# Grouped attention: heads of two key groups in one unit, tiles side by side, normalisation on GpSimd

### What is the reference?

```python
B, S, D = x.shape                                  # 2, 256, 512
h = _rms(x, ln_w)
q = (h @ wq).reshape(B, S, 32, 64)
k = (h @ wk).reshape(B, S, 8, 64)
v = (h @ wv).reshape(B, S, 8, 64)
q, k = _rope(q, k)
k = jnp.repeat(k, 4, axis=2); v = jnp.repeat(v, 4, axis=2)
scores = jnp.einsum('bhqd,bkhd->bhqk', q, k) / 8
scores = jnp.where(causal, scores, -1e30)
attn = jax.nn.softmax(scores, -1)
o = jnp.einsum('bhqk,bkhd->bqhd', attn, v).reshape(B, S, 2048)
x = x + o @ wo
```

### What was edited?

A unit now holds two heads of two neighbouring key groups. The query weights are put in that order on the host, keys are transposed into `ga_kT` without zeros, and `ga_kbd` with its memset is gone. Each head's scores are a 64-row matmul of its own (rows 0 to 63 and 64 to 127), each head's values a 64-column tile of its own. The two heads' scores go to different banks of three. GpSimd multiplies by the reciprocals. Two of three copies of the transposes move to VectorE. Probabilities have three buffers, transposed ones four, and the transposes two pairs of banks; transposes run two units, and values three units, behind the first step of the loop.

```diff
@@ gpsimd
+            for n in range(N):
+                pool.wait_ge(recip_ready, n + 1)
+                for t, (at, w) in enumerate(((0, S), (S, P))):
+                    p = r.p[:, n % 3, :, at:at + w]
+                    last = pool.tensor_tensor(p, p, spread(r.recip[:, n % 2, 2 * t:2 * t + 2], 2, w), ALU.mult)
+                last.then_inc(probs_ready, 1)
@@ vector
-            dve.memset(r.kbd[:, :], 0.0).then_inc(zeroed, 1)
...
-                dve.tensor_tensor(r.s[:, n % 2, :], ps[:, 2 * (n % 2):2 * (n % 2) + 2, :].rearrange("p a b -> p (a b)")[:, 0:W1 + W0],
-                                  r.mask[:, :], ALU.add).then_inc(masked_done, 1)
+                for e in range(2):
+                    dve.tensor_tensor(r.s[:, n % 2, e, :], ps[:, (2 * n + e) % 3, 0:W], r.mask[:, :], ALU.add).then_inc(masked_done, 1)
...
-                own.mark(dve.reciprocal(r.recip[:, :], r.sums[:, n % 2, :]))
-                own.wait(dve)
-                dve.tensor_tensor(p1, p1, spread(r.recip[:, 0:2], 2, S), ALU.mult)
-                dve.tensor_tensor(p0, p0, spread(r.recip[:, 2:4], 2, P), ALU.mult).then_inc(probs_ready, 1)
+                dve.reciprocal(r.recip[:, n % 2, :], r.sums[:, n % 2, :]).then_inc(recip_ready, 1)
...
+            for n in range(N + 3):
+                if valid(n - 3) and not on_act(n - 3):
+                    columns(n - 3)
+                if valid(n):
+                    mask_and_max(n)
+                if valid(n - 1):
+                    invert_sums(n - 1)
@@ scalar
-                act.activation(r.oT[rows, chunk:chunk + 2, b * S:(b + 1) * S],
-                               ps[rows, 6 + n % 2, :].rearrange("p (e t) -> p e t", e=2), ACT.Copy).then_inc(oT_ready, 1)
+                act.activation(r.oT[:, hp, b * S:(b + 1) * S], ps[:, 7, 0:S], ACT.Copy).then_inc(oT_ready, 1)
...
+            for n in range(N + 3):
+                if valid(n):
+                    exponent(n)
+                if valid(n - 2) and on_act(n - 2):
+                    columns(n - 2)
+                if valid(n - 3):
+                    store_heads(n - 3)
@@ tensor
-                for k in range(FKV if c < 0 else GP):
-                    last = pe.transpose(ps[:, bank + k // 4, (k % 4) * P:(k % 4 + 1) * P], r.roped[:, n % 2, k * P:(k + 1) * P], m.ident[:, :])
+                for k in range(GP):
+                    last = pe.transpose(ps[:, 4 + n % 4, k * P:(k + 1) * P], r.roped[:, n % 2, k * P:(k + 1) * P], m.ident[:, :])
...
-                pe.matmul(ps[:, 2 * (n % 2), :], r.qT[:, hp, b * S + P:b * S + 2 * P], k_both, start=True, stop=True)
-                pe.matmul(ps[:, 2 * (n % 2) + 1, 0:W0].rearrange("p (e k) -> p e k", e=2), r.qT[:, hp, b * S:b * S + P],
-                          k_both.rearrange("p (e k) -> p e k", e=2)[:, :, 0:P], start=True, stop=True).then_inc(scores_done, 1)
+                for q0, k1, at in ((P, S, 0), (0, P, S)):
+                    for e in range(2):
+                        rows = slice(FD * e, FD * e + FD)
+                        last = pe.matmul(ps[:, (2 * n + e) % 3, at:at + k1], r.qT[rows, hp, b * S + q0:b * S + q0 + P],
+                                         r.kT[rows, hp // FG, b * S:b * S + k1], start=True, stop=True)
...
+                for e in range(2):
+                    rows, g = slice(FD * e, FD * e + FD), 2 * (hp // FG) + e
+                    pe.matmul(ps[rows, 7, 0:S], r.v[:, 2 * b, g * FD:(g + 1) * FD], r.pT[:, n % 4, e * S:(e + 1) * S],
+                              start=True, stop=False, tile_position=(0, FD * e), skip_group_check=True)
+                for e in range(2):
+                    rows, g = slice(FD * e, FD * e + FD), 2 * (hp // FG) + e
+                    last = pe.matmul(ps[rows, 7, P:S], r.v[:, 2 * b + 1, g * FD:(g + 1) * FD], r.pT[:, n % 4, 2 * S + e * P:2 * S + (e + 1) * P],
+                                     start=False, stop=True, tile_position=(0, FD * e), skip_group_check=True)
...
             scores(0)
-            scores(1)
-            for n in range(len(units)):
-                if n + 2 < len(units):
-                    scores(n + 2)
-                if n >= 1:
-                    weigh_values(n - 1)
-                transposes(n)
+            for n in range(N + 3):
+                if valid(n + 1):
+                    scores(n + 1)
+                if valid(n - 2):
+                    transposes(n - 2)
+                if valid(n - 3):
+                    weigh_values(n - 3)
```

More of the change, by code:

```diff
@@ L750, in gqa_block @@
     v_in_psum, v_ready, proj_in_psum, rot_done = sem("ga_v_in_psum"), sem("ga_v_ready"), sem("ga_proj_in_psum"), sem("ga_rot_done")
-    roped, roT_in_psum, roT_ready, zeroed = sem("ga_roped"), sem("ga_roT_in_psum"), sem("ga_roT_ready"), sem("ga_zeroed")
+    roped, roT_in_psum, roT_ready = sem("ga_roped"), sem("ga_roT_in_psum"), sem("ga_roT_ready")
     scores_done, masked_done, exp_done = sem("ga_scores_done"), sem("ga_masked_done"), sem("ga_exp_done")
@@ L755, in gqa_block @@
     x1_added, negmax_done = sem("ga_x1_added"), sem("ga_negmax_done")
+    recip_ready, pT_by_act = sem("ga_recip_ready"), sem("ga_pT_by_act")
     NQ = FH * FD // E
@@ L760, in gqa_block @@
     units = [(b, hp) for b in range(B) for hp in range(FH // 2)]
-    W1, W0 = 2 * S, 2 * P
+    N = len(units)
+    W = S + P
+    on_act = lambda n: n % 3 == 2
+    by_act = lambda n: sum(on_act(k) for k in range(n + 1))
+    valid = lambda n: 0 <= n < N
     with nc.Block(no_gpsimd_drain=True) as block:
@@ L783, in _ @@
                 a, b = r.ropeA[:, n % 2, :], r.ropeB[:, n % 2, :]
[L784 to L792, removed]
+                pool.tensor_tensor(r.roped[:, n % 2, :], a, b, ALU.add).then_inc(roped, 1)
+            for n in range(N):
[4 more added lines that the diff above has]
+                last.then_inc(probs_ready, 1)
         @block.vector
@@ L828, in mask_and_max @@
                     dve.wait_ge(exp_done, n - 1)
-                s1 = r.s[:, n % 2, 0:W1].rearrange("p (e k) -> p e k", e=2)
-                s0 = r.s[:, n % 2, W1:W1 + W0].rearrange("p (e k) -> p e k", e=2)
-                dve.tensor_tensor(r.s[:, n % 2, :], ps[:, 2 * (n % 2):2 * (n % 2) + 2, :].rearrange("p a b -> p (a b)")[:, 0:W1 + W0],
-                                  r.mask[:, :], ALU.add).then_inc(masked_done, 1)
-                dve.wait_ge(masked_done, n + 1)
-                dve.tensor_reduce(r.negmax[:, n % 2, 0:2], s1, AX.X, ALU.max, negate=True)
@@ L835, in mask_and_max @@
-                dve.tensor_reduce(r.negmax[:, n % 2, 2:4], s0, AX.X, ALU.max, negate=True).then_inc(negmax_done, 1)
-            def normalise(n):
-                dve.wait_ge(exp_done, n + 1)
-                if n >= 1:
-                    dve.wait_ge(probs_ready, n)
-                own.mark(dve.reciprocal(r.recip[:, :], r.sums[:, n % 2, :]))
-                own.wait(dve)
-                p1 = r.p[:, n % 2, 0:W1].rearrange("p (e k) -> p e k", e=2)
-                p0 = r.p[:, n % 2, W1:W1 + W0].rearrange("p (e k) -> p e k", e=2)
-                dve.tensor_tensor(p1, p1, spread(r.recip[:, 0:2], 2, S), ALU.mult)
-                dve.tensor_tensor(p0, p0, spread(r.recip[:, 2:4], 2, P), ALU.mult).then_inc(probs_ready, 1)
@@ L848, in _ @@
-            mask_and_max(0)
-            for n in range(len(units)):
-                if n + 1 < len(units):
-                    mask_and_max(n + 1)
-                normalise(n)
+                for e in range(2):
+                    dve.tensor_tensor(r.s[:, n % 2, e, :], ps[:, (2 * n + e) % 3, 0:W], r.mask[:, :], ALU.add).then_inc(masked_done, 1)
+                dve.wait_ge(masked_done, 2 * n + 2)
+                dve.tensor_reduce(r.negmax[:, n % 2, 0:2], r.s[:, n % 2, :, 0:S], AX.X, ALU.max, negate=True)
@@ new lines, in mask_and_max, with invert_sums, columns @@
+                dve.tensor_reduce(r.negmax[:, n % 2, 2:4], r.s[:, n % 2, :, S:W], AX.X, ALU.max, negate=True).then_inc(negmax_done, 1)
+            def invert_sums(n):
+                dve.wait_ge(exp_done, n + 1)
+                if n >= 2:
+                    dve.wait_ge(probs_ready, n - 1)
+                dve.reciprocal(r.recip[:, n % 2, :], r.sums[:, n % 2, :]).then_inc(recip_ready, 1)
+            def columns(n):
+                dve.wait_ge(pT_in_psum, n + 1)
+                if n >= 4:
+                    dve.wait_ge(av_done, n - 3)
+                bank = 3 + 2 * (n % 2)
+                dve.tensor_copy(r.pT[:, n % 4, :], ps[:, bank:bank + 2, :].rearrange("p a b -> p (a b)")[:, 0:2 * W]).then_inc(pT_ready, 1)
@@ L864, in _ @@
                 act.activation(r.v[:, i, :], ps[:, 4 + i, :], ACT.Copy).then_inc(v_ready, 1)
-            act.wait_ge(zeroed, 1)
             for n, (i, c) in enumerate(ropes):
@@ L868, in _ @@
                 act.wait_ge(roT_in_psum, n + 1)
[L869 to L877, removed]
+                to, scale = (r.kT[:, :, i * P:(i + 1) * P], 1.0) if c < 0 else (r.qT[:, c * GP:(c + 1) * GP, i * P:(i + 1) * P], FD ** -0.5)
```

(106 more changed lines are left out.)

### Where does the old version spend its time?

How to read it: one execution, slowest core, us unless ns; L and a number is a source line. 1 busy time by engine, 2 the same in 40 slices (tenths; PEclk the granted TensorE clock), 3 DMA queues, 4 the chain that set the end, 5 groups by cost and what they waited for, 6 DMA issues and landing times. The chain is left out here.

```text
span 1653.2 us, 36665 instructions
## 1 busy us (share of the span) xinstructions
PE 1521.7 (92%) x14882; PEld 885.2 (54%) x14882; DVE 1025.4 (62%) x1792; ACT 1042.3 (63%) x1624; POOL 698.9 (42%) x313
## 2 busy tenths in 40 slices
PE   4899999999999999999969878989998789999996
PEld 2455555555555555555434534544443777888875
DVE  5655555555555555555542644358830799999895
ACT  3688888888888888888821521248931455665553
POOL 1455555555555555555500312320001244567775
PEclk8999999999999999999989578999999699999998
DMA  3111111113211111111040001000011488989995
GB/s 127 52 46 46 42 45 46 46 45 140 73 46 46 41 44 46 46 46 40 8 166 0 1 20 82 0 1 1 1 52 43 178 289 310 335 298 315 320 312 151
DMA packets 35878, 163.28 MB, mean 99 GB/s; under 512 B 4480, under 2 KB 4864, under 8 KB 26368
## 3 DMA queue, kind: packets, MB, share of 16 engines
q1 hardware_dynamic: 26928, 105.63, 18.4%
q0 software_dynamic: 8784, 55.32, 11.0%
HBM read 151.49 MB, written 9.44 MB: 97 GB/s over the span
## 5 line engine op out<-in xcount | busy, mean ns | idle before, releaser
L359 POOL TENSOR_TENSOR krstd<-kvar,neg_half 128x16 f32<-128x16 f32 x128 | 417.9, 3265 | 392.8 <-DVE kvar L374 392.8
L338 ACT ACTIVATE probs<-ps 128x1024 f32<-128x1024 f32 x512 | 495.8, 1025 | 123.9 <-PE ps L467 123.9
L482 PE MATMUL ps<-probs,v 128*17 128x256 f32 x4096 | 245.7, 380 | 0.0
L441 PE MATMUL ps<-w_hi,ctx_hi 128*128 128x512 f16 x512 | 195.3, 381 | 5.3 <-DVE ctx_lo L365 2.8
L443 PE MATMUL ps<-w_hi,ctx_lo 128*128 128x512 f16 x512 | 194.0, 379 | 0.0
L442 PE MATMUL ps<-w_lo,ctx_hi 128*128 128x512 f16 x512 | 194.0, 379 | 0.0
L1380 PE MATMUL ps<-mo_blockT,mo_w_hi 128*128 128x128 f16 x992 | 169.6, 220 | 1.6 <-ACT mo_blockT L1148 1.1
L1381 PE MATMUL ps<-mo_blockT,mo_w_hi 128*128 128x128 f16 x992 | 169.6, 220 | 0.0
L1382 PE MATMUL ps<-mo_blockT,mo_w_lo 128*128 128x128 f16 x992 | 169.6, 220 | 0.0
L1208 DVE SCALAR_TENSOR_TENSOR mo_w_lo<-mo_w_raw,mo_w_hi 128x2048 f16<-128x2048 f32 x62 | 150.1, 2421 | 21.2 <-ACT mo_w_hi L1142 21.1
L482 PEld LDWEIGHTS ps<-probs,v 128*17 128x17 f32 x4096 | 107.4, 97 | 103.3 <-DVE v L385 25.1
(11 more groups left out here) (246 smaller groups left out, 2758.9 us busy)
## 6 DMA issues: line engine op xcount, KB each, us to landing
ctx_raw<-in_ctx SPq DMA_DIRECT2D x128, 256.0 KB, 2.6
mo_w_raw<-in_experts SPq DMA_DIRECT2D x16, 2048.0 KB, 8.5
mo_w_raw<-in_experts SPq DMA_DIRECT2D x16, 1024.0 KB, 8.3
ga_wq<-in_ffn_wq SPq DMA_DIRECT2D x1, 4096.0 KB, 16.2
ga_wo<-in_ffn_wo SPq DMA_DIRECT2D x1, 4096.0 KB, 12.5
wkv_raw<-in_xattn_wkv SPq DMA_DIRECT2D x1, 2048.0 KB, 11.6
out<-x SPq DMA_DIRECT2D x5, 256.0 KB, 6.5
x<-in_x SPq DMA_DIRECT2D x1, 1024.0 KB, 5.2
```

The lines of the kernel that those rows point to most:

```text
L338: act.activation(r.probs[:, (n % 2) * GROUPS + g, :], score_ps[g % 2].rearrange("p a b -> p (a b)"), ACT.Exp, scale=XD ** -0.5).then_inc(e ...
L359: pool.tensor_tensor(r.krstd[:, :], r.kvar[:, :], m.neg_half[:, 0:SH], ALU.pow).then_inc(krstd_done, 1)
L441: pe.matmul(kv_ps, x_hi, r.w_hi[:, at], start=c == 0, stop=False)
L482: last = pe.matmul(acc[g // 2][32 * k:32 * k + VW, (g % 2) * S:(g % 2 + 1) * S], r.v[:, n % VRING, g * GH + k, :], r.probs[:, (n % 2) * GR ...
```

### How fast was the old version?

| What | Value |
|---|---|
| Median of three runs | 1650.7 us |
| Profiled execution, own time | 1655.02 us |
| Its span in the profile | 1653.2 us |
| TensorE matmul busy | 1521.7 us, 92% |
| VectorE busy | 1025.4 us, 62% |
| ScalarE busy | 1042.3 us, 63% |
| GpSimd busy | 698.9 us, 42% |
| Mean granted TensorE clock | 0.959 of full speed |

### What happened to the run time?

Change in run time: -0.86%.

The changed kernel took 1644.05 us (median of 4 runs, 1638.82 to 1648.58); the kernel before took 1656.95 us beside it (median of 4: the three runs known at the start and one of 1667.36). The ratio is 0.9914, with a 95% interval from 0.9886 to 0.9942: 0.9% faster. The forecast was 1653 us, nearly no change.

The account below looks back on a forecast made before the run. The prediction took TensorE to bound the grouped units, and doubted its clock would stay full after the change. Its sum was 1650.7 + 2 (units) - 2.3 (rope stage) + 3 (fill, drain, slow start), about 1653 us; range 1632 to 1677.

Parts of the forecast that it names:

- TensorE bounds the units before, 98.00 of 98 us busy: Grouped attention before the change: TensorE sets the 3.45 us unit period, at clock 1.00, with VectorE and ScalarE at 89%.
- The tiles halve scores and values: 2.16 us of TensorE per unit: Grouped units: scores and values fall from 2.57 to 1.29 us; with 0.88 of transposes, 2.16 at full clock, 4.3 at half.
- At full clock VectorE would bound the unit, at 2.9 to 3.0 us, 16 us saved: Grouped units, if the clock stays full: VectorE's work plus waits sets the period, saving 16 us.
- forecast 2.8: VectorE's work per grouped unit: 3.08 us, less normalising multiplies, plus two thirds of a copy and the split mask add.
- The clock will alternate between both levels, and the pace will be near 3.5 us, as in the self-attention: Grouped units: TensorE's clock switches between full and half, keeping the period near 3.5 us, 32 x 0.05 = +2 us.
- +2 us: Forecast term for the 32 grouped units, 0.05 us slower each, from the expected alternating clock.
- The 81% busy that the forecast leaned on: TensorE's busy share in the self-attention, where the clock averages 0.64, used to predict the grouped units' clock.
- Filling, draining and a slow start cost +3 us: Grouped stage's ends: deeper fill and drain, GpSimd in the chain, output projection starting at half clock, about +3 us.
- The rope stage gives 2.3 us: Rope stage ahead of the grouped units: 16 of 96 transposes go, 13.6 x 16 / 96 = -2.3 us.

### Why was the prediction wrong?

The main cause of the 0.9% is the side-by-side tiles. TensorE set the pace of the 32 grouped units, 3.47 us each, and the tiles cut its work, so that the pace fell to 2.96 us and the stage from 121.0 to 106.4 us. With scores and values put back one after the other, and the GpSimd normalisation and deep buffers kept, the pace was 3.54 us and the kernel took 1.0016 (0.9991 to 1.0041) of the time before. With the tiles kept and VectorE's relief undone (the multiplies back on VectorE, all copies of the transposes back on ScalarE) it took 0.9918 (0.9885 to 0.9950), as much as with the whole change (0.9914). What the deeper buffers add beside the tiles was not separated.

Point by point:

- *TensorE bounds the units before, 98.00 of 98 us busy.* Right, as the row shows, at clock 1.00. With the tiles undone TensorE's work alone was again 3.40 us per unit, 96% of the pace of 3.54.
- *The tiles halve scores and values: 2.16 us of TensorE per unit.* The direction was right, the size short: TensorE was busy 59.21 of 70 us, or 59.21 / 70 x 2.96 = 2.50 us per unit. Scores took 0.92 us for 1.58 one after the other, values 0.65 and 0.39 us for 1.03 and 0.61: a factor of 1.6 to 1.7. The Trainium skill, TensorEngine Tiling (Array Packing), section Theoretical Speedup, gives "Up to 2×" for a dimension of 64 or less. The traces agree with the "up to": 1.6 to 1.7 here.
- *At full clock VectorE would bound the unit, at 2.9 to 3.0 us, 16 us saved.* The number was right (2.96 us; 14.6 us off the stage), the reason only half, and so in part luck: VectorE's work was 2.64 us per unit (forecast 2.8) and it was 89% busy. It was held up by the order of its own queue. With its copy of the transposes moved behind the mask, and nothing else changed, it was 99% busy, the unit took 2.61 us, the stage 91.3 us and the kernel 0.9808 (0.9792 to 0.9824) of the time before.
- *The clock will alternate between both levels, and the pace will be near 3.5 us, as in the self-attention.* This is the step that failed, and it decided the forecast: +2 us was put in where the units gave about -16 (32 x (2.96 - 3.47)). The clock was at half only from about 1098 to 1111 us and then 1.00 through the steady units, with TensorE 85% busy. It stayed at 1.00 with half of each tile left out (32 rows, 32 columns), and, with half of the values' columns left out, at TensorE 76% busy. One stage's clock was carried over to another without a row that tied it to what they share. The 81% busy that the forecast leaned on was read at a mean clock of 0.64; in the 10 us of that window at full clock (955 to 965) TensorE was 63% busy, far from the 85% here. Whether that is why the clocks differ is not shown.
- *Filling, draining and a slow start cost +3 us.* Stage less 32 steady units: 121.0 - 111.0 = 10.0 us before, 106.4 - 94.7 = 11.7 after, so +1.7. Right in kind. It is also where the relief's gain went: with the relief undone a steady unit takes 3.10 us, and the filling and draining 106.5 - 99.2 = 7.3. The half clock of the filling also ended sooner there, at about 1107 us in place of 1111.
- *The rope stage gives 2.3 us.* Right in kind, 1.8 us in size. From the first weight load of the keys' projection to the first scores it is 1098.1 - 1015.5 = 82.6 us before and 1096.2 - 1015.4 = 80.8 after, and 80.8 or 80.9 in all six other kernels, which have 16 transposes fewer too. The start of the scores itself varies more (1095.3 to 1100.6 us), by what lies ahead of this stage.

The corrected sum, from the 1656.95 us that the kernel before took beside the new one: 1656.95 - 16.3 (units, 32 x 0.51) + 1.7 (filling) - 1.8 (rope stage) = 1640.6 us, with 1644.05 measured. In the profiled pair the output projection began 16.5 us earlier, but the span fell by 10.6 us: the experts' stage, from VectorE's first instruction on `mo_h` to the end, grew from 373.7 to 379.6 us, though its code is the same. It was 375.2 us with the tiles undone, 373.5 with the scores alone one after the other, 379.2 with the relief undone, 375.4 with half of each tile left out, 380.1 with half of the values' columns left out, and 377.9 with the copy moved behind the mask. Whether it varies by itself, or lengthens when it starts earlier, is open. It takes back 5.9 of the 16.5 us here. With the moved copy it takes back no more than that: the further 15.1 us off the grouped stage came through in the time (a further 1.1%, about 17 us). That the result lies within 1% of the forecast is luck, then, and no merit of the expected clock: the units gave 16 us where the forecast had a loss of 2, and the experts' stage took a part of it back.

The tool of thought that was missing is the round. Each engine's queue is in program order. VectorE had "copy of unit n - 3, then mask of unit n"; TensorE had "scores of n + 1, then transposes of n - 2". Three score banks tie scores to the mask add, and the copy's place ties the mask add to the transposes. A round can be added up: copy 0.96, first add 0.55, scores 0.92, transposes 0.87 are 3.3 us, where VectorE's own work in a unit with a copy is 2.90 (its step from mask add to mask add once the copy is moved). Measured were 3.24 and 3.64 us in the two units with a copy and 2.06 in the one without. The copy and the transposes could be read from the trace before; the add and the scores would have been estimates. The Trainium skill, the same page, section PSUM Bottleneck, says that after a fourfold speedup of TensorE the copies out of PSUM may become the limit, and to use both ScalarE and VectorE for them. The traces agree in part, at a smaller speedup: here it was the place of the copy in the queue that held the pace. Sharing alone brought nothing (0.9914 against 0.9918), sharing with the later place 0.9808.

### What carries over to other kernels?

Where a profile shows TensorE busy without a gap on matmuls that use half of its rows or columns, tiles side by side are worth trying first; count on a factor of 1.6 to 1.7 from them, not 2. Once they are in, look for rounds between in-order queues: an engine that is neither full nor idle, with waits on both sides, points to one, and moving a single instruction in a queue can be worth as much as the whole change. Don't carry a granted clock from one stage to another, and don't compare busy shares that were read at different clocks; take a range that includes full clock and test the cause by itself.

### What did the runs show of the hardware?

- The granted clock was 1.00 through the steady units with TensorE 76% busy (53.32 of 70 us), while the self-attention of the kernel before, 81% busy, had a mean of 0.64 (40.32 of 50 us, 920 to 970). In the 16 us in which the units fill (1096 to 1112) it was 0.57 with TensorE busy for 12.22 us, and 1.00 with 12.33 us when the tiles were undone. So the busy share of a row alone doesn't tell the clock.
- Two 64-row score matmuls in different banks of PSUM overlap: a unit's scores took 0.92 us for 1.58. Two 64-column value matmuls in one bank, on different partitions of it, did as well (0.65 for 1.03).
- GpSimd's multiplies beside VectorE cost its maxima nothing that can be seen: the wide one took 686 ns with them and without them. GpSimd itself took 1039 ns for the wide multiply, VectorE 692.
